# Four attention layers in one kernel: full-row cross matmuls, a later selection in layer 0, and value products over 512 query columns

## What was changed

Four things change. The cross matmuls of layers 1 to 3 go over 128 rows: `ctx_keys_in` copies an item's keys, by transfers of SyncE, into `KCZ`, a tile that GpSimd zeroes once, with the even and the odd heads' keys in columns of their own, and writes zeros over the old maxima in `QX`; a unit of the cross maxima is then two matmuls of 154 columns where it was four of 77, and all units wait for both halves of `QX`. GpSimd copies an item's context values in the slot before, behind the query parts. In layer 0 every step of the selection stands six points later (`TOP`), and a slot has 44 points where it had 38. A group of `values_of` is one set of four matmuls over 512 query columns at one point, where it was two sets over 256 at two points.

```diff
+        KCZ = KC[:, 0, :, :].rearrange("p j n -> p (j n)")[:, 0:2 * J * NC].rearrange("p (j i n) -> p j i n", j=J, i=2)
...
-        POINTS0 = max(28 + Z_TURN + 3, Z_NORM[-1] + 1)
+        POINTS0 = max(TOP + 28 + Z_TURN + 3, Z_NORM[-1] + 1)
...
         def score_point(u):
-            return (0, 1)[u] if u < 2 else 4 * u - 4
+            return TOP + ((0, 1)[u] if u < 2 else 4 * u - 4)
...
+            def ctx_keys_in(n):
+
+                l, b = item(n)
+                if n == 0:
+                    sp.wait_ge(S["prep_stacked"], 16 * (12 * NL + 4))
+                for i in range(2):
+                    sp.dma_start(KCZ[64 * i:64 * i + ROWS_FULL, :, i, :],
+                                 KC[64 * i:64 * i + ROWS_FULL, l, :, NC * b:NC * b + NC]).then_inc(S["xk_in"], 16)
+                    sp.dma_start(QX[64 * i + ROW_MAX:64 * i + ROW_MAX + 3, :, :], QS[64:67, :, :]).then_inc(S["xk_in"], 16)
...
                         sp.wait_ge(S["late_consts"], LATE_CROSS)
+                    ctx_keys_in(n1)
                     stack_parts(QX, qxp, QUERY_PART, S["x_part"], n1, (S["x_in0"], S["x_in"]), 0)
...
                     g.memset(QX, 1.0).then_inc(S["late_consts"], 1)
+                    pool.wait_ge(S["t_scores"], 8 * B)
+                    g.memset(KCZ, 0.0).then_inc(S["late_consts"], 1)
...
+                if item(n1)[0]:
+                    ctx_values_in(n1)
...
-            def values_of(n, grp, part):
+            def values_of(n, grp):
...
                 for g in range(4):
                     hd = 4 * q + g
-                    ins = mm(PS[32 * g:32 * g + 32, BANK_V, cols], VA[:, kt, 32 * hd:32 * hd + 32],
-                             GP[:, 4 * (u % 2) + g, cols], start=grp % 8 == 0 and part == 0,
-                             stop=grp % 8 == 7 and part == 1, skip_group_check=True)
-                if part:
-                    ins.then_inc(S["b_pv"], 1)
+                    ins = mm(PS[32 * g:32 * g + 32, BANK_V, :], VA[:, kt, 32 * hd:32 * hd + 32],
+                             GP[:, 4 * (u % 2) + g, :], start=grp % 8 == 0, stop=grp % 8 == 7,
+                             skip_group_check=True)
+                ins.then_inc(S["b_pv"], 1)
...
-                r = slice(64 * i, 64 * i + ROWS_FULL)
-                mm(PS[0:NC, BANK_2[0], :], KC[r, l, j, NC * b:NC * b + NC], QX[r, j, :]).then_inc(S["xb_ready"], 1)
+                mm(PS[0:NC, BANK_2[0], :], KCZ[:, j, i, :], QX[:, j, :]).then_inc(S["xb_ready"], 1)
...
-                if u % 8 == 0:
-                    pe.wait_ge(S[("x_in0", "x_in")[i]], 96 * (n + 1))
+                t, quarter = u // 4, u % 4
+                if u == 0:
+                    pe.wait_ge(S["xk_in"], 64 * (n + 1))
+                    pe.wait_ge(S["x_in0"], 96 * (n + 1))
+                    pe.wait_ge(S["x_in"], 96 * (n + 1))
...
-                for jj in range(4):
-                    j = 4 * half + jj
-                    ins = mm(PS[:, BANK_1, NC * jj:NC * jj + NC], QX[r, j, P * t:P * t + P],
-                             KC[r, l, j, NC * b:NC * b + NC])
+                for jj in range(2):
+                    j = 2 * quarter + jj
+                    ins = mm(PS[:, BANK_1, 2 * NC * jj:2 * NC * jj + 2 * NC], QX[:, j, P * t:P * t + P],
+                             KCZ[:, j, :, :].rearrange("p i n -> p (i n)"))
...
-                    if item(s)[0] and p % 4 in (1, 3) and p >= 5:
-                        values_of(s, p // 4 - 1, p % 4 // 2)
+                    if item(s)[0] and p % 4 == 1 and p >= 5:
+                        values_of(s, p // 4 - 1)
...
-                    if seq(c) and p < 32:
-                        u, phase = divmod(p, 4)
+                    if seq(c) and 0 <= p - TOP < 32:
+                        u, phase = divmod(p - TOP, 4)
...
+TOP = 6
```

More of the change, by code:

```diff
@@ L238, in build @@
             c1_st c1_ag c1_ve c1_rs c1_xn c1_xnT c1_h x_qps x_q x_part x_in xa_ready xa_used xa_m xa_mTps xa_mT
-            xa_rows xb_kv xb_ready xb_exp xb_pv xb_u c2_T c2_rec c2_on c2_onT c2_oT c2_yps c2_y c2_yb c2_x c2_st
+            xa_rows xk_in xb_kv xb_ready xb_exp xb_pv xb_u c2_T c2_rec c2_on c2_onT c2_oT c2_yps c2_y c2_yb c2_x c2_st
             c2_ag c2_ve c2_rs c2_xn c2_xnT c2_h ff_ps ff_hid z_q_in z_q_in0 z_k_in z_k_in0 z_x_in z_x_in0
@@ L288, in build @@
         BANK_FF = BANK_2 + BANK_B
-        LATE_QUERIES, LATE_KEYS, LATE_CROSS = 8, 9, 10
+        LATE_QUERIES, LATE_KEYS, LATE_CROSS = 8, 9, 11
         def item(n):
@@ L555, in _ @@
                         deviation(S["c1_ve"], S["c1_rs"], ve, rstd, order1("cross", s))
-                    if seq(c) and p % 4 == 3 and p < 32:
-                        u = 8 * c + p // 4
+                    if seq(c) and (p - TOP) % 4 == 3 and 0 <= p - TOP < 32:
+                        u = 8 * c + (p - TOP) // 4
                         pool.wait_ge(S["t_w2"], u + 1)
@@ L593, in _, with ctx_values_in @@
             pool.wait_ge(S["late_consts"], LATE_QUERIES)
+            def ctx_values_in(n):
+                l, b = item(n)
+                if n:
+                    pool.wait_ge(S["xb_pv"], 4 * n)
+                for s2 in range(2):
+                    src = VC[:, l, b, 64 * s2:64 * s2 + 64].rearrange("p (h d) -> p h d", d=HD)
+                    dst = VX[:, 256 * s2:256 * s2 + 256].rearrange("p (h e) -> p h e", e=32)
+                    if s2:
+                        pool.wait_ge(S["xb_kv"], 2 * n + 1)
+                    g.tensor_copy(dst[:, :, 16 * s2:16 * s2 + 8], src).then_inc(S["xb_kv"], 1)
+                pool.wait_ge(S["xb_kv"], 2 * n + 2)
             for s in SLOTS:
@@ L597, in _ @@
                 l, b = item(n)
[L598 to L608, removed]
                 if s == -1:
@@ L759, in _ @@
                             n = 8 * c + u
-                            if p == 4 * u + 2:
+                            if p == TOP + 4 * u + 2:
                                 act.wait_ge(S["t_negm"], n + 1)
@@ L775, in _ @@
                                     S["t_sx"], 1)
-                            if p == 4 * u + Z_TURN + 1:
+                            if p == TOP + 4 * u + Z_TURN + 1:
                                 act.wait_ge(S["t_pT"], n + 1)
@@ L972, in maxima_of @@
                     S["a_ready"], 1)
-            def values_of(n, grp, part):
+            def values_of(n, grp):
                 q, kt, u = QUADS[grp // 4], grp % 4, 16 * n + grp
                 pe.wait_ge(S["b_exp"], 4 * u + 4)
-                cols = slice(L // 2 * part, L // 2 * part + L // 2)
                 if grp % 8 == 0 and u:
@@ L1018, in cross_maxima @@
             def cross_maxima(n, u):
-                l, b = item(n)
-                i, t, half = u // 8, u // 2 % 4, u % 2
-                if u % 8 == 0:
-                    pe.wait_ge(S[("x_in0", "x_in")[i]], 96 * (n + 1))
+                t, quarter = u // 4, u % 4
[3 more added lines that the diff above has]
+                    pe.wait_ge(S["x_in"], 96 * (n + 1))
                 if u:
@@ L1026, in cross_maxima @@
                     pe.wait_ge(S["a_mT"], 2 * (n + 2) + 1)
-                r = slice(64 * i, 64 * i + (ROWS + 1 if l in (1, 2) else ROWS))
-                for jj in range(4):
-                    j = 4 * half + jj
-                    ins = mm(PS[:, BANK_1, NC * jj:NC * jj + NC], QX[r, j, P * t:P * t + P],
-                             KC[r, l, j, NC * b:NC * b + NC])
+                for jj in range(2):
+                    j = 2 * quarter + jj
+                    ins = mm(PS[:, BANK_1, 2 * NC * jj:2 * NC * jj + 2 * NC], QX[:, j, P * t:P * t + P],
+                             KCZ[:, j, :, :].rearrange("p i n -> p (i n)"))
                 ins.then_inc(S["xa_ready"], 1)
@@ L1103, in _ @@
                                 ins.then_inc(S["t_scores"], 1)
-                            if p == 4 * u + Z_TURN:
+                            if p == TOP + 4 * u + Z_TURN:
                                 pe.wait_ge(S["t_pw"], n + 1)
@@ L1113, in _ @@
                                 ins.then_inc(S["t_pT"], 1)
-                            if p == 4 * u + Z_TURN + 2:
+                            if p == TOP + 4 * u + Z_TURN + 2:
                                 t, part = divmod(u, 2)
@@ L1270, in _ @@
                         parts_turned(m3h[:, 1], BANK_1, S["a_m"], 2 * s + 1, S["a_mTps"], 24)
-                    if item(s)[0] and p % 4 in (1, 3) and p >= 5:
-                        values_of(s, p // 4 - 1, p % 4 // 2)
+                    if item(s)[0] and p % 4 == 1 and p >= 5:
+                        values_of(s, p // 4 - 1)
                     if l1:
-                        if p in (1, 2):
-                            values_of(n1, 15, p - 1)
+                        if p == 1:
+                            values_of(n1, 15)
                         if p in (4, 7):
@@ L1698, in _ @@
                             u = XA_AT.index(p)
-                            i, t, half = u // 8, u // 2 % 4, u % 2
+                            t, quarter = u // 4, u % 4
```

(2 more changed lines are left out.)

## The program it belongs to

```python
def block(l, x, ctx):                    # B=4, L=512, C=128, H=16, hd=8
    h = norm(x)                          # modulated or weighted by layer
    q, k, v = heads(h @ Wq), heads(h @ Wk), heads(h @ Wv)
    s = q @ k.T / sqrt(hd)               # layer 0: rolled windows of 64; layer 1: rotary, block mask
    x = x + gate(softmax(s) @ v @ Wo)
    q, k, v = heads(norm(x) @ Wcq), heads(ctx @ Wck), heads(ctx @ Wcv)
    s = q @ k.T / sqrt(hd)               # 512 x 77 a head; layers 1, 2 masked
    if l == 0:
        s, v = top16(s, v)
    x = x + gate(softmax(s) @ v @ Wco)
    return x + gate(feed_forward(norm(x)))
```

## Where the time went without the edit

| | before |
|---|---|
| time, median of 3 runs | 1913.26 us (1911.71 to 1917.0) |
| the profiled execution's own time | 1913.02 us |
| its span in the profile | 1911.2 us |
| mean granted TensorE clock | 0.835 of full speed |
| TensorE matmul busy | 1453.5 us (76%) |
| VectorE busy | 1131.1 us (59%) |
| ScalarE busy | 924.0 us (48%) |
| GpSimd busy | 502.8 us (26%) |
| chain that ended last, by engine | TensorE 53%, VectorE 16%, issue 11%, ScalarE 7% |

### One profiled run, no edit

One profiled execution on the slowest core, in us unless ns is written; L12 is line 12 of the kernel. 1 busy time (PEld: TensorE's weight loads), 2 busy tenths in 40 slices (PEclk: granted clock), 3 DMA queues, 4 the chain that ended last, 5 costly groups with the idle time before them and its releaser, 6 DMA issues.

```text
span 1911.2 us, 30223 instructions
## 1 busy us (share of the span) xinstructions
PE 1453.5 (76%) x10934; PEld 624.6 (33%) x10934; DVE 1131.1 (59%) x4006; ACT 924.0 (48%) x1707; POOL 502.8 (26%) x641
## 2 busy tenths in 40 slices
PE   4124455565754379999999999999999999998756
PEld 4113343443332023333333333333333333333212
DVE  2322858584763487776757676766676666662121
ACT  0002435353541026556565666666666666666422
POOL 2011323232244530523131414232331313101010
PEclk9555566655886579999999999999999999998765
DMA  5123030301000110202020202020111111101010
GB/s 191 39 34 48 5 49 5 49 5 18 1 1 12 44 35 4 52 20 35 10 42 5 47 13 47 16 38 20 35 29 26 35 20 36 19 8 24 5 20 5
DMA packets 51869, 54.85 MB, mean 29 GB/s; under 512 B 14779, under 2 KB 47515, under 8 KB 51352
## 3 DMA queue, kind: packets, MB, share of 16 engines
q1 hardware_dynamic: 39048, 38.69, 10.5%
q0 software_dynamic: 12672, 14.23, 3.8%
HBM read 9.10 MB, written 1.05 MB: 5 GB/s over the span
## 4 chain that ended last, share of the span: by engine, by line
PE 53%; DVE 16%; issue 11%; ACT 7%; POOL 4%; DMA 4%; SPq 4%; POOLq 0%; DVEq 0%; ACTq 0%
PE PS L895 46%; PE PS L936 5%; DVE minus_max L1550 4%; ACT hidden L685 2%; DVE out_normed L1530 2%; SPq L367 2%; POOL room L561 1%; DVE cross_minus_max L1701 1%; DVE stats L1518 1%; PE PS L1111 1%; POOL room L564 1%; DMA rope<-in_rope 1%; DMA room<-out_rows 1%; DMA room<-room 1%; ACT probs L678 1%
## 5 line engine op out<-in xcount | busy, mean ns | idle before, releaser
L678 ACT ACTIVATE probs<-PS 128x512 f32<-128x512 f32 x768 | 450.8, 595 | 345.9 <-PE PS L895 339.4
L1550 DVE TENSOR_REDUCE minus_max<-PS 128x1 f32<-128x512 f32 x512 | 347.6, 687 | 220.2 <-PE PS L895 217.4
L895 PE MATMUL PS<-room 128*128 128x512 bf16 (+1 forms) x776 | 287.6, 385 | 5.3 <-DVE minus_max L1550 4.0
L895 PE MATMUL PS<-probs,values 128*32 128x256 f32 (+1 forms) x4096 | 277.8, 373 | 1.1 <-ACT probs L735 1.1
L488 POOL TENSOR_TENSOR rstd<-ve,minus_half 128x4 f32<-128x4 f32 x48 | 49.2, 1025 | 835.5 <-DVE ve L1525 835.2
L1547 DVE CUSTOM_DVE_ANT_0 ctx_keys_stacked<-PS,self_bias 128x512 bf16<-128x512 f32 x256 | 172.1, 688 | 92.9 <-PE PS L895 90.4
L685 ACT ACTIVATE hidden<-PS 77x512 f32<-77x512 f32 x192 | 113.8, 593 | 89.0 <-PE PS L895 88.6
L895 PE MATMUL PS<-ctx_keys_stacked,room 48*128 48x77 bf16 (+1 forms) x1024 | 75.1, 213 | 94.9 <-issue 52.7
L895 PE MATMUL PS<-k_stacked,q_stacked 48*64 48x64 bf16 (+1 forms) x704 | 92.5, 287 | 63.1 <-DMA k_stacked<-qk_parts 25.5
L895 PEld LDWEIGHTS PS<-probs,values 128*32 128x32 f32 (+1 forms) x4096 | 88.2, 123 | 150.0 <-issue 99.0
L895 PE MATMUL PS<-out_channels,weights 128*128 128x512 f32 x184 | 108.5, 703 | 14.5 <-ACT probs L792 9.2
(11 more groups left out here) (210 smaller groups left out, 2349.6 us busy)
## 6 DMA issues: line engine op xcount, KB each, us to landing
k_stacked<-qk_parts POOLq DMA_DIRECT2D x144, 32.0 KB, 2.8
room<-qk_parts SPq DMA_DIRECT2D x144, 32.0 KB
room<-qk_parts POOLq DMA_DIRECT2D x144, 32.0 KB, 3.2
room<-room SPq DMA_DIRECT2D x72, 64.0 KB
room<-room POOLq DMA_DIRECT2D x72, 64.0 KB, 4.7
weights<-in_wpack SPq DMA_DIRECT2D x1, 4480.0 KB
q_stacked<-qk_parts SPq DMA_DIRECT2D x48, 64.0 KB
k_stacked<-qk_parts SPq DMA_DIRECT2D x48, 64.0 KB
```

The lines of the kernel that those rows point to most:

```text
L678: a_.activation(GP[:, 4 * (grp % 2) + p % 4, :], PS[:, BANK_B[p % 2], :], ACT.Exp).then_inc(S["b_exp"], 1)
L895: return t_.matmul(o, a, m, start=start, stop=stop, **kw)
L1550: v.tensor_reduce(mneg[:, t, 2 * j + i:2 * j + i + 1], PS[:, BANK_A[a % 2], :], AX.X, ALU.max, negate=True).then_inc(S["a_used"], 1)
```

## Timing with the edit

The edit saved 2.2% of the run time.

The changed kernel takes 1871.39 us (median of 4 runs, 1870.75 to 1872.18) where the kernel before takes 1912.95 us beside it: a ratio of 0.9779 (95% interval 0.9762 to 0.9796), 41.6 us less. The profiled execution took 1871.56 us; its span is 1869.7 us.

A forecast was written before the change was run, and what follows sets the result against it. The prediction took TensorE's program order to set the pace in layers 1 to 3, as far as VectorE can follow. Its terms, 27 + 15 + 32 - 15 = 59 us less, gave 1854 us, between 1815 and 1892.

The forecast's parts named there:

- What bounds the stage: Layers 1 to 3: TensorE, busy 94%, sets the pace by program order; time taken from its stream counts, as VectorE follows.
- Value products, 27 us less: Products of probabilities and values: a group holds TensorE 1.00 us instead of 1.14 us, 16 groups of 12 items, 27 us.
- Cross maxima, 15 us less: Units of two 154-column matmuls take 0.13 us instead of 0.24 us: 21 us over 192 units, of which 15 us count.
- 12 us of stall: First cross-maxima unit of each item waits for both halves of the stacked queries: 1 us per item, 12 us lost.
- 3 us for transfers and memset: Cross edits' added cost: the new transfers and the memset of the key tile, 3 us more.
- Layer 0, 32 us less: Heads of layer 0's slots: selection six steps later leaves four 13 us gaps to window scores, 8 us each, 32 us.
- The other side: Every item: key copy and queries' second half arrive late, TensorE stalls 7 us (84 us), 1938 us; chance of slower 0.05.

## Review

### Why the forecast held, and which of its terms were wrong

The forecast was 59 us less, and 41.6 us were measured. The main cause of the measured gain is the full rows of the cross matmuls: with the cross edits alone (the copied keys, the full rows, the units of two matmuls, the earlier copy of the context values) the kernel took 0.9882 of the time before, about 22 us less, and layers 1 to 3 were 25.7 us shorter in its profile. In the kernel before, a matmul over 52 or 48 rows held TensorE's stream about 0.1 us longer than one over 128 (a cross score 0.34 us where it is 0.24 us over full rows), because the weights of the next matmul were loaded only behind it and not under it. The second cause is the later selection: alone it made layer 0 21.5 us shorter, in the changed kernel layer 0 is 24.6 us shorter. The value products over 512 columns, the forecast's second largest term, gave nothing.

The edits don't add up from their runs alone. Alone they gave 22 us (cross edits), 16 us (selection) and a loss of 13 us (value products), together 25 us, where the changed kernel gained 42 us. With the value products put back in halves it gained 44 us, where the cross edits and the selection alone make 38 us. So the value products cost 13 us alone and no measurable time here (7 us in the kernel with the units begun later), although a steady slot (the time for one item in layers 2 and 3) is longer with them in both places (93.1 us where it was 91.4 us alone, 90.4 us where it is 89.4 us without them). About 5 us of the rest is what the selection alone lost behind layer 0 in its profile; why the remaining gain comes only together is open.

- **What bounds the stage.** The forecast said that TensorE's program order sets the pace and that its shorter stream comes off the end as far as VectorE can follow. That the order sets the pace is right: moving work between two points, with none added, changed the time by up to 0.7%. The limit behind it was misread: it is not VectorE's total, which was only 66% busy, but how evenly TensorE's work lies between a result and its next use.
- **Value products, 27 us less: the wrong sign, and the step that failed.** The size of the block was right (1.00 us where two halves held 1.14 us), but its saving did not come off the end. Alone the edit made the kernel slower, 1.0070 (1.0055 to 1.0085), with layers 1 to 3 10.6 us longer. Two halves of 256 columns put at one point cost the same, 1.0071, so it is the grain and not the width: the second half had filled the stream while ScalarE or VectorE turned a result around. Without it TensorE waited 83.7 us in 900 us instead of 45.7 us, for the two copies of normalized activations alone 17.2 us instead of 1.5 us. With the block two points later in the changed kernel these waits were gone and others came (the reductions of the cross maxima 44.8 us instead of 25.3 us), and it got slower still, 0.9841 of the time before where the changed kernel has 0.9779.
- **Cross maxima, 15 us less, with 12 us of stall against it and 3 us for transfers and memset.** A unit went from 0.24 to 0.15 us; the forecast had 0.13 us. Its reason, half the instructions, is not what the trace shows: the 77-column matmuls start 0.04 us apart and the 154-column ones 0.08 us apart, the same per column. What fell is the end of the unit: the matmul behind it started 0.126 us after the last 77-column one, three times the 0.04 us, but 0.071 us after the last 154-column one, no more than its own columns. That is the effect of the rows, as in the cross scores. The stall came, a little larger than allowed: from 640 us on TensorE waited 31.4 us for the queries' transfers, where it had waited 14.5 us, and behind four of these waits the granted clock fell to its lower level for a few us, as it did twice in the kernel before behind waits of 0.92 and 0.93 us for VectorE. With the units begun at point 38 the kernel took 0.9741 of the time before, against 0.9779. The maxima's net gain, where the forecast had 0, is the difference between all cross edits alone and full rows in the cross scores alone: 10 us in the profiles' layers 1 to 3 (25.7 and 15.6 us), 6 us by the ratios (0.9882 and 0.9913), whose intervals overlap.
- **Cross scores, not in the sum.** The forecast gave them nothing, since the number of columns stays. With full rows in the cross scores alone the kernel took 0.9913 of the time, and the next matmul started 0.24 us behind a cross score instead of 0.34 us; 192 scores at 0.10 us are 19 us, an estimate, and about 17 us were measured. The Trainium skill (TensorEngine Tiling (Array Packing), Key Properties) says that changing the tiling mode, not just the tile, drains TensorE. By that rule a matmul in another layout costs its neighbours time beyond its columns. The trace agrees: 0.10 us more for a score over 52 rows with a 128-row matmul behind it, and two value sets that hold 1.14 us apart but 1.01 us in one block.
- **Layer 0, 32 us less.** The mechanism was right, the size too large: the first maximum's wait fell from 26.6 to 4.3 us in two slots. Four equal gains of 8 us were counted; the slots gave 14.7, 6.8 and 6.6 us, and the last stretch lost 5.0 us, because there the delayed selection runs on behind the feed-forward parts. Spread beside it, these took the stretch from 163.0 to 159.2 us.
- **The other side, 7 us of stall at every item, 1938 us.** Its mechanism was real, its size was not: 1.1 to 2.3 us in the steady slots and no more than 4.0 us at any item but the last, whose 9.1 us were 7.0 us in the kernel before. So the time stayed far below.

That the total came within its range is partly luck. The value products were 27 us too good, or more, and layer 0 7 to 11 us; the 22 to 26 us of the cross edits, which the forecast put at 0, made up for most of that.

Open: the copy of the context values in the slot before was never run alone. From 850 to 1750 us TensorE waited nowhere for that copy in the kernel before, so a share of it in the cross edits' gain could only be indirect. How much the value products cost inside the changed kernel is known only as 3 to 9 us from pairs of profiles; putting the halves back in the changed kernel gave 0.9770 against 0.9779, which is no measurable difference, and with the late units 0.9704 against 0.9741.

### What to carry to other kernels

In a finely interleaved stream, a piece of independent work is worth its length and also the waits that it covers; before merging two pieces into one, look at which result is being turned around at the point that loses its piece. Count a small matmul by the distance to the next start, not by its duration or its columns, and look where the next weight load starts: here one in another row or column layout than its neighbours cost more, and zero rows that made it full were free (0.41 us with 52 rows and with 128). An edit that makes one unit need everything at once should move the unit to where everything has arrived.

### What the runs showed of the hardware that was not expected

- A matmul of 512 columns over 52 rows with a 128-row matmul behind it holds the stream 0.34 us, over 128 rows 0.24 us. Over 128 rows the next weight load starts 0.24 us ahead of its matmul, under the running one; behind 52 rows it starts 0.004 us ahead and takes 0.10 us.
- Sixteen float32 matmuls of 256 columns in 32-column tiles hold it 1.01 us in one block, two blocks of eight 0.57 us each.
- TensorE's granted clock fell to its lower level behind waits of only 0.92 to 2.33 us within a stage that is otherwise at the upper level, while other waits of 1.1 to 1.4 us at the same point of a slot left it there; the matmul behind took 0.63 us instead of 0.39 us. With the units begun later, so that these waits were gone, the steady slots stayed at the upper level.
